# Perceiver block on one core: the first queries' products taken tile by tile, the first keys part by part, and a last key job of 392 columns

### Which function is being tuned?

```python
q = layernorm(x) @ Wq.T + bq          # 8 x 64 x 512
k = context @ Wk.T + bk               # 8 x 1601 x 512
v = context @ Wv.T + bv
attn = softmax(einsum('bihd,bjhd->bhij', q, k) / sqrt(32))
x = x + einsum('bhij,bjhd->bihd', attn, v) @ Wo.T + bo
x = x + linear_attention(layernorm(x))      # over the 64 rows of a batch
x = x + top2_of_8_experts(layernorm(x))
```

### What was edited?

- The queries' high-by-high products run per tile (128 columns), as soon as a tile and a weight block are there, between the transposes; of the ten products of ones between the transposes one is left. In all they are 36 matmuls of 128 columns, four of 384 and four of 512 instead of 16 of 512.
- zt_low now adds 2 to ring_free a tile, and the queries' low halves have a semaphore of their own, q_lo_ok.
- The four first key jobs run block by block of the context: all four jobs' matmuls for k = 0, then k = 1, then k = 2, each block waiting for its own low half alone.
- SP starts to stack the queries when their high halves are there (hi_ok), with the eight DMAs of the high half first; four with the low half follow after q_lo_ok. DVE makes the low halves of queries 2 and 3 between those of the keys. In all later batches the order of the twelve DMAs is also high half first.
- DVE makes the low half of the third job of FIRST[3] ahead of the loop; only the fourth stays in the loop's first step.
- A key job n = 3 has 392 columns (SHORT) in place of 403. The eleven columns of padding are filled with the job's last eleven columns, by a second instruction on ACT and a second on DVE.

```diff
+SHORT = NKV - (NCH - 1) * CH
 # stack_queries
-            for a in range(4):
-                for part, hl in enumerate((0, 0, 1)):
+            if b == 0:
+                sp.wait_ge(hi_ok, TT + KD)
+            for part, hl in enumerate((0, 0, 1)):
+                if b == 0 and hl:
+                    sp.wait_ge(q_lo_ok, KD)
+                for a in range(4):
                     sp.dma_start(q3[...], q_all[...]).then_inc(q_in, 16)
...
-            sp.wait_ge(ring_free, TT + KD)
             stack_queries(sp, 0)
 # project
-                t = slice(n * CH, (n + 1) * CH)
-                return split_mm(ring[:, bank, 0:CH],
+                t = slice(n * CH, min((n + 1) * CH, NKV))
+                return split_mm(ring[:, bank, 0:t.stop - t.start],
 # tensor
-            for t in range(TT):
+            def first_turned(t):
                 pe.wait_ge(xn_ok, t + 1)
...
+            def high_products(k, t0, t1):
+                for c in range(KD):
+                    q_products(k, c, 0, (t0, t1))
+
+            first_turned(0)
+            nc.tensor.matmul(scores[:, 0, :], first_ones[:, 0:P], first_ones, start=True, stop=True)
+            first_turned(1)
+            pe.wait_ge(w_hi_ok, 1)
+            pe.wait_ge(hi_ok, 1)
+            high_products(0, 0, 1)
+            first_turned(2)
+            pe.wait_ge(hi_ok, 2)
+            high_products(0, 1, 2)
+            pe.wait_ge(w_hi_ok, 2)
+            high_products(1, 0, 1)
+            first_turned(3)
+            high_products(1, 1, 2)
+            pe.wait_ge(hi_ok, 3)
+            high_products(0, 2, 3)
+            high_products(1, 2, 3)
+            pe.wait_ge(w_hi_ok, 3)
+            high_products(2, 0, 3)
             pe.wait_ge(hi_ok, TT)
-            for k in range(KD):
-                pe.wait_ge(w_hi_ok, k + 1)
-                for c in range(KD):
-                    q_products(k, c, 0)
-            pe.wait_ge(ring_free, TT)
+            for k in range(KD - 1):
+                high_products(k, TT - 1, TT)
+            pe.wait_ge(w_hi_ok, KD)
+            high_products(KD - 1, 0, TT)
+            pe.wait_ge(ring_free, 2 * TT)
...
-            pe.wait_ge(ctx_lo_first, 1)
-            pe.wait_ge(ctx_lo_ok, KC - 1)
             pe.wait_ge(w_lo_ok, KD + 1)
-            for g in range(4, 8):
+            for k in range(KC):
+                if k:
+                    pe.wait_ge(ctx_lo_ok, k)
+                else:
+                    pe.wait_ge(ctx_lo_first, 1)
+                for m, job in enumerate(FIRST[0]):
+                    _, c, part = job
+                    mm = split_mm(ring[:, m, 0:CH], [...], [...], first=k == 0, last=k == KC - 1)
+                    if k == KC - 1:
+                        mm.then_inc(ring_full, 1)
+            n += len(FIRST[0])
+            for g in range(5, 8):
 # high halves (low halves on DVE likewise)
+        def key_columns(n):
+            if n < NCH - 1:
+                return [(slice(n * CH, (n + 1) * CH), slice(0, CH))]
+            return [(slice(n * CH, NKV), slice(0, SHORT)), (slice(NKV, TP), slice(SHORT - (TP - NKV), SHORT))]
...
+                for to, at in key_columns(n):
+                    a = nc.scalar.activation(staged[(c + 1) % 2][0][:, to], ring[:, bank, at],
+                                             ACT.Identity, bias=bqk[:, 1, c:c + 1])
 # vector, head
-                zt_low(t, ring[:, t, :]).then_inc(ring_free, 1)
+                zt_low(t, ring[:, t, :]).then_inc(ring_free, 2)
...
+            query_low(0)
+            query_low(1)
+            first_low(dve, wv_raw, (wkv_hi[:, 1], wkv_lo[:, 1]), KD + 1)
+            for m, job in enumerate(FIRST[0]):
+                if m >= 2:
+                    query_low(m)
                 dve.wait_ge(hi_ok, n + 1)
+                lo_job(job, n % RING).then_inc(ring_free, 1)
                 n += 1
...
-                for m, job in enumerate(FIRST[g - 4][:2 if g == 7 else None]):
+                for m, job in enumerate(FIRST[g - 4][:3 if g == 7 else None]):
...
-            def last_first_uses():
-                for n, job in zip((PRE - 2, PRE - 1), FIRST[3][2:]):
-                    dve.wait_ge(hi_ok, n + 1)
-                    lo_job(job, n % RING).then_inc(ring_free, 1)
+            def last_first_use():
+                dve.wait_ge(hi_ok, PRE)
+                lo_job(FIRST[3][3], (PRE - 1) % RING).then_inc(ring_free, 1)
```

More of the change, by code:

```diff
@@ L190, in perceiver_kernel @@
         ctx_lo_first = sem("ctx_lo_first")
+        q_lo_ok = sem("q_lo_ok")
         half_ok, bias_ok = sem("half_ok"), sem("bias_ok")
@@ L1176, in _, with q_products @@
                 mm.then_inc(ring_full, 1)
-                for _ in range(3 if t < TT - 1 else 1):
-                    nc.tensor.matmul(scores[:, 0, :], first_ones[:, 0:P], first_ones, start=True, stop=True)
-            def q_products(k, c, part):
+            def q_products(k, c, part, tiles=(0, TT)):
                 a, b = P3[part]
-                return nc.tensor.matmul(scores[:, c, :], w_mem[:, a, k, c * P:(c + 1) * P], (zt_hi, zt_lo)[b][:, k, :],
-                                        start=k == part == 0, stop=k == KD - 1 and part == 2)
-            pe.wait_ge(hi_ok, TT)
-            for k in range(KD):
-                pe.wait_ge(w_hi_ok, k + 1)
-                for c in range(KD):
-                    q_products(k, c, 0)
-            pe.wait_ge(ring_free, TT)
+                s = slice(tiles[0] * P, tiles[1] * P)
+                return nc.tensor.matmul(scores[:, c, s], w_mem[:, a, k, c * P:(c + 1) * P], (zt_hi, zt_lo)[b][:, k, s],
+                                        start=k == part == tiles[0] == 0, stop=k == KD - 1 and part == 2)
+            def high_products(k, t0, t1):
[19 more added lines that the diff above has]
+            high_products(2, 0, 3)
+            pe.wait_ge(hi_ok, TT)
+            for k in range(KD - 1):
[3 more added lines that the diff above has]
+            pe.wait_ge(ring_free, 2 * TT)
             for c in range(KD):
@@ L1201, in _ @@
                 n += 1
-            pe.wait_ge(ctx_lo_first, 1)
-            pe.wait_ge(ctx_lo_ok, KC - 1)
             pe.wait_ge(w_lo_ok, KD + 1)
-            for g in range(4, 8):
+            for k in range(KC):
[5 more added lines that the diff above has]
+                    _, c, part = job
+                    mm = split_mm(ring[:, m, 0:CH], [(wkv_hi[:, 0, k, c * P:(c + 1) * P], wkv_lo[:, 0, k, c * P:(c + 1) * P])],
+                                  [(ctx_hi[:, 0, k, part * CH:(part + 1) * CH], ctx_lo[:, 0, k, part * CH:(part + 1) * CH])],
+                                  first=k == 0, last=k == KC - 1)
+                    if k == KC - 1:
+                        mm.then_inc(ring_full, 1)
+            n += len(FIRST[0])
+            for g in range(5, 8):
                 if g == 7:
@@ L1276, in hi_job @@
                 _, c, n = job
-                return nc.scalar.activation(staged[(c + 1) % 2][0][:, n * CH:(n + 1) * CH], ring[:, bank, 0:CH],
-                                            ACT.Identity, bias=bqk[:, 1, c:c + 1])
+                for to, at in key_columns(n):
+                    a = nc.scalar.activation(staged[(c + 1) % 2][0][:, to], ring[:, bank, at],
+                                             ACT.Identity, bias=bqk[:, 1, c:c + 1])
+                return a
             _, hf, t0, nt = job
@@ L1436, in lo_job @@
                 _, c, n = job
-                hi, lo = (half[:, n * CH:(n + 1) * CH] for half in staged[(c + 1) % 2])
-                return nc.vector.scalar_tensor_tensor(lo, ring[:, bank, 0:CH], bqk[:, 1, c:c + 1], hi, ALU.add, ALU.subtract)
+                hi, lo = staged[(c + 1) % 2]
+                for to, at in key_columns(n):
+                    d = nc.vector.scalar_tensor_tensor(lo[:, to], ring[:, bank, at], bqk[:, 1, c:c + 1], hi[:, to],
+                                                       ALU.add, ALU.subtract)
+                return d
             _, hf, t0, nt = job
@@ L1534, in _, with query_low @@
             dve.wait_ge(bias_ok, 1)
[L1535 to L1538, removed]
+            def query_low(c):
+                dve.wait_ge(hi_ok, TT + c + 1)
+                nc.vector.scalar_tensor_tensor(q_all[:, 1, c, :], scores[:, c, :], bqk[:, 0, c:c + 1],
+                                               q_all[:, 0, c, :], ALU.add, ALU.subtract).then_inc(q_lo_ok, 1)
+            n = TT + KD
+            query_low(0)
[4 more added lines that the diff above has]
+                    query_low(m)
                 dve.wait_ge(hi_ok, n + 1)
-                nc.vector.scalar_tensor_tensor(q_all[:, 1, c, :], scores[:, c, :], bqk[:, 0, c:c + 1],
-                                               q_all[:, 0, c, :], ALU.add, ALU.subtract).then_inc(ring_free, 1)
+                lo_job(job, n % RING).then_inc(ring_free, 1)
                 n += 1
-            for g in range(4, 8):
+            for g in range(5, 8):
                 if g == 7:
@@ L1578, in batch @@
                     else:
```

(2 more changed lines are left out.)

### Where does the old version spend its time?

How to read it: one execution, slowest core, us unless ns; L and a number is a source line. 1 busy time by engine, 2 the same in 40 slices (tenths; PEclk the granted TensorE clock), 3 DMA queues, 4 the chain that set the end, 5 groups by cost and what they waited for, 6 DMA issues and landing times.

```text
span 714.7 us, 18034 instructions
## 1 busy us (share of the span) xinstructions
PE 699.7 (98%) x7496; PEld 529.4 (74%) x7496; DVE 549.4 (77%) x904; ACT 477.9 (67%) x731; POOL 310.3 (43%) x117
## 2 busy tenths in 40 slices
PE   8999999999999999999999999999998989999998
PEld 3687888888888888888888888887866666654443
DVE  7767877878787888878788878789888886875552
ACT  5558778877887787788778878988857853111120
POOL 2007635755763575368437645744333442400000
PEclk9999999999999999999999999999999999999999
DMA  8533474345337344733543473356542221103301
GB/s 321 181 73 93 87 228 99 97 123 168 72 83 221 91 100 89 227 72 75 151 137 78 90 234 90 77 144 173 148 130 54 82 74 60 60 5 114 118 0 59
DMA packets 41184, 81.79 MB, mean 114 GB/s; under 512 B 21616, under 2 KB 21744, under 8 KB 39440
## 3 DMA queue, kind: packets, MB, share of 16 engines
q1 hardware_dynamic: 41104, 80.66, 40.8%
HBM read 38.38 MB, written 1.05 MB: 55 GB/s over the span
## 4 chain that ended last, share of the span: by engine, by line
PE 85%; DVE 10%; ACT 2%; issue 2%; DMA 1%; SPq 0%; POOL 0%; ACTq 0%; POOLq 0%; DVEq 0%
PE banks L334 69%; PE banks L1133 6%; PE banks L1162 6%; DVE tile_mx L1448 1%; PE banks L1141 1%; DVE probs L1460 1%; PE banks L1146 1%; PE banks L472 1%; DVE kv_mem L1441 1%; DVE stats L310 1%; DVE ctx_lo L1532 1%; DVE zt_lo L323 1%; DMA xs<-in_x 0%; DVE kv_mem L804 0%; ACT probs L1322 0%
## 5 line engine op out<-in xcount | busy, mean ns | idle before, releaser
L1070 POOL TENSOR_TENSOR pp<-probs,pp 124x1664 f16<-124x1664 f32 x63 | 210.8, 3346 | 267.7 <-ACT pp L1318 267.7
L334 PE MATMUL banks<-wkv_hi,ctx_hi 128*124 128x256 f16 (+1 forms) x624 | 171.8, 275 | 0.0
L334 PE MATMUL banks<-wkv_hi,ctx_lo 128*124 128x256 f16 (+1 forms) x624 | 170.1, 273 | 0.0
L334 PE MATMUL banks<-wkv_lo,ctx_hi 128*124 128x256 f16 (+1 forms) x624 | 170.1, 273 | 0.0
L1448 DVE TENSOR_REDUCE tile_mx<-banks 124x128 f32<-124x1664 f32 x64 | 121.0, 1891 | 45.6 <-PE banks L1133 45.6
L334 PE MATMUL banks<-ctx_hi,wkv_hi 128*128 128x403 f16 x384 | 128.6, 335 | 0.4 <-DVE q_all L1540 0.4
L334 PE MATMUL banks<-ctx_hi,wkv_lo 128*128 128x403 f16 x384 | 128.4, 334 | 0.0
L334 PE MATMUL banks<-ctx_lo,wkv_hi 128*128 128x403 f16 x384 | 128.3, 334 | 0.0
L1460 DVE TENSOR_TENSOR probs<-banks,mx_row 124x1664 f32<-124x1664 f32 x63 | 118.3, 1878 | 2.2 <-ACT mx_row L1309 1.6
L1322 ACT ACTIVATE probs<-probs 124x1664 f32<-124x1664 f32 x63 | 100.2, 1591 | 18.8 <-DVE probs L1460 18.6
L1318 ACT CAST pp<-probs 124x1664 f16<-124x1664 f32 x63 | 99.4, 1577 | 0.0
(11 more groups left out here) (179 smaller groups left out, 1034.6 us busy)
## 6 DMA issues: line engine op xcount, KB each, us to landing
ctx_raw<-in_ctxt SPq DMA_DIRECT2D x24, 806.0 KB, 6.5
kv_mem<-kst SPq DMA_DIRECT2D x192, 100.8 KB, 2.2
kv_mem<-zt_hi SPq DMA_DIRECT2D x128, 100.8 KB, 2.2
ctx_raw<-in_we SPq DMA_DIRECT2D x8, 1024.0 KB, 5.0
kv_mem<-zt_lo SPq DMA_DIRECT2D x64, 100.8 KB, 2.2
q<-q_all SPq DMA_DIRECT2D x96, 16.0 KB, 1.9
xs<-in_x SPq DMA_DIRECT2D x4, 256.0 KB, 4.1
kv_mem<-in_wq SPq DMA_DIRECT2D x4, 256.0 KB, 5.7
```

The costliest lines, as they stand in the source:

```text
L334: mm = nc.tensor.matmul(dst, (lh, ll)[a], (rh, rl)[b], start=first and i == 0, stop=last and i == n - 1)
L1070: nc.gpsimd.tensor_tensor(p_lo, pair_of(n), p_hi, ALU.subtract).then_inc(p_lo_ok, 1)
```

### How long did it take before?

| what | us |
|---|---|
| median of 3 runs (lowest, highest) | 716.96 (716.49, 717.33) |
| the profiled execution's own time | 716.74 |
| its span, first to last instruction | 714.7 |
| PE busy in the span | 699.7 (98%) |
| DVE, ACT, POOL busy | 549.4, 477.9, 310.3 |

### What was expected?

PE bounds the loop, with idle gaps in the head. Gains of 2.14 + 1.04 + 1.15 = 4.33 us take 716.74 to 712.4, plus 0.2 for the median: 712.6 us, range 711.7 to 714.4.

### Did it help?

Faster: a run takes 0.63% less time than it did.

| | before | after |
|---|---|---|
| median, us | 716.96 (716.49 to 717.33) | 712.81 (712.60 to 713.08) |
| profiled execution, us (span) | 716.74 (714.7) | 712.75 (710.7) |

The ratio is 0.9937, 95% interval 0.9924 to 0.9949: faster by 0.5 to 0.8%. The forecast was 712.6 in a range of 711.7 to 714.4.

A forecast was written before the change was run, and what follows sets the result against it.

The forecast's parts named there:

- Part 1: Head, queries' products by tiles: they end at 14.34 instead of 15.92, 1.58 us sooner.
- The rival with dearer small matmuls: Head: 128-column matmuls cost more than their columns, 81 ns or 0.109 us each; 713.2 or 713.9 us; chance 0.07.
- the slope: Matmul price: 0.42 ns a column with next to no fixed part, so 0.056 us for 128 columns.
- Part 2: Head, first keys block by block: keys start 2.14 us sooner; first value job waits 0 to 0.1 us, taken as 0.
- its two terms, 1.58 and 0.56: Head: 1.58 us from products by tiles plus 0.56 from no longer waiting for a bank, 2.14 together.
- Part 3: Head, stacking: keys' stack starts near 32.8 instead of 35.2; data at 39.7, PE at 40.3, cost 0.
- Part 4: Third pair's scores: second chunk's last low half made sooner, so the whole wait of 1.04 us goes.
- Part 5: Loop, 392 columns in key jobs: 0.042 us a job, 1.26 over 30 jobs; net 1.15, bounds 0.9 and 1.3.
- minus 0.11: Loop: cost in us of the second instruction in one odd step with a weight split, key's low halves on the chain.
- far ahead of use: Later batches: the changed order of the DMAs changes no count and lies well before the data are needed; cost 0.
- The sum: Whole kernel: 2.14 + 1.04 + 1.15 = 4.33 us gained.
- The slow rival: Head: PE's clock falls and stays down, 10.4 us of products take twice as long; 722.8 us; chance 0.02.

The follow-up runs named there:

- experiment 7: Changed kernel with five more 128x11 VectorE instructions in each of the first 30 last-part key jobs, writing a spare place; 715.87 us, ratio 0.9977.
- experiment 3: Kernel before with only the queries' products by tiles, up to the zt_lo products; 719.0 us, ratio 1.0007, no change.
- experiment 4: Changed kernel, but the first queries' stack waits for all low halves before its first transfer; 717.17 us, ratio 1.0000.
- experiment 5: Changed kernel with the low half of the third job of FIRST[3] back in the loop's first step; 713.93 us, ratio 0.9952.
- Experiment 12: Changed kernel without the 14 products of ones at the start; 714.60 us, ratio 0.9951.
- experiment 8: Changed kernel with the next batch's queries' stack issued behind the key stack of step 3 instead of ahead of it; 768.32 us, ratio 1.0700.
- experiment 2: Changed kernel with the first four key jobs one after the other, waiting first for all three low blocks; 714.89 us, ratio 0.9961.

### Why was the prediction right, point by point?

- *Part 1.* The products by tiles ended at 14.10 (forecast 14.34; 0.16 of the difference is the constants' landing, from 7.87 to 7.71), at 0.056 a small matmul. ACT was the pace up to there (PE waited 0.55 for a weight block at 9.57). The rival with dearer small matmuls falls: all 32 took 2.85 us, 2.86 by the slope. The Trainium skill ("TensorE: Matmul & The Clock Gate", section Back-to-back issue gap) gives about 81 ns for a pair of 128 columns, by which the 32 would take 3.5, an estimate from the page's figure; the trace does not agree with it.
- *Part 2.* Keys at 21.01 (forecast 21.25), values at 27.27 (27.4). The wait for the first bank was 0.07 to 0.1, at the edge of the 0 to 0.1 given; in experiment 7's execution, where ACT made the key weights' high half 1.0 later, it was 0.34. What the sum hid is that its two terms, 1.58 and 0.56, are not separate: experiment 3 gives 0 for the first alone.
- *Part 3.* Landing at 39.5 (39.7), PE at 40.20 (40.3): no wait. The landing's number is luck. The forecast had the keys' stack at 32.8, and its sixth transfer at 36.0 with 3.7 to land; it began at 33.16, the sixth was issued at 37.38, 1.4 later than forecast, and landed after 2.2. With the 3.7 of the trace before PE would have waited 0.9. Experiment 4 shows that the early start is needed, at 4.7 us from the turn.
- *Part 4.* 1.04 us, as forecast; experiment 5 gives it back with the same wait.
- *Part 5.* Forecast 1.15 net. 0.0435 a job instead of 0.042, but 31 jobs and not 32, of which 28 count (not the two in the steps with a weight split, nor the last): 1.22. VectorE's second instruction costs 0.13 and is paid in two steps, not in one; I had one on the chain from the earlier trace rows and did not follow the other split. Net 0.96, and less the gap at pair 55 0.69 in this execution. The step that was mis-sized is "minus 0.11": it was 0.26.
- *What stood in no step.* The key stack before pair 55 has no room in batch 6: 0 to 0.83 us. The prediction looked at the later batches' query transfers and found them "far ahead of use"; the queries are, but the keys queued behind them are not. That these keys' stack now starts 0.13 later against PE stood in no step either.
- *The sum.* 4.33 forecast; 3.99 between the two profiled executions (716.74 to 712.75), 4.15 between the medians. The head gave 0.13 more than forecast, helped by the early landing of the constants (0.16); part 5 gave 0.2 less, and the gap took 0.27.
- *The slow rival* did not come. Experiment 12 shows that even a head that starts at 1.2 GHz is back at 2.4 GHz some 13 us in, before the zt_lo products; what a clock that stays down would cost no run shows.

### What carries over to other kernels?

Before adding terms, ask of each whether the next wait behind it is already there: making a stage early is worth nothing until what its consumer waits for last is early too. Work added to an engine with idle time is free only in the steps in which it has any, so look at the few where it leads. And a transfer that is moved in a queue moves everything behind it: look at what lands later, not only at the wait that goes. The waits of 3.2 and 6.9 us in experiments 4 and 8 cost PE more than themselves, as the clock was low behind them.

### What did the runs show of the hardware?

- After an idle time of 6.9 us (experiment 8) PE's 256-column matmuls start 0.21 apart instead of 0.109, at 1.2 GHz; from 116.75 the spacing is 0.17 for 403 columns again. After 3.19 us (experiment 4) PE works at the full pace for 1.4 us more, and only then are 256 columns 0.21 apart, until 49. The idle times of 1.48 (experiment 2) and 2.19 us (experiment 3) and the gaps of up to 0.7 us in the changed head did not bring the clock down.
- Small key transfers issued right behind 2.4 MB of loads land after a median of 6.0 us instead of 2.2, though they go elsewhere. The DMA engines' busy share is 0.98 meanwhile, 0.56 in the changed kernel; whether the order in the queue or the busy engines hold them up no run separates.
- Of two back-to-back VectorE instructions of eleven columns from PSUM each costs 0.12 to 0.14 us (experiment 7: five in 0.68), while 213 ns are drawn.
- The second tile of x lands up to 1.4 us later in some executions (experiment 3) than in others, and the whole kernel with it. Edits of 1 us in the head are better read from the trace, from a common event on.
